# Accumulating writes of expert jobs that wait for lower-numbered experts instead of for every job before

**Trace summary.** How to read it: one execution, slowest core, us unless ns; L and a number is a source line. 1 busy time by engine, 2 the same in 40 slices (tenths; PEclk the granted TensorE clock), 3 DMA queues, 4 the chain that set the end, 5 groups by cost and what they waited for, 6 DMA issues and landing times. The chain is left out here.

```text
span 1394.2 us, 24186 instructions
## 1 busy us (share of the span) xinstructions
PE 1117.1 (80%) x6053; PEld 762.3 (55%) x6054; DVE 792.1 (57%) x1891; ACT 438.5 (31%) x820; POOL 769.1 (55%) x995
## 2 busy tenths in 40 slices
PE   2688732699999999817999999999429999999994
PEld 2576511466666666514556655665216766666663
DVE  1465474588888888626777888776222222222221
ACT  0343300222222212113655665654203222222221
POOL 1255631266566666523656887887734555555553
PEclk7799965899999999966999999999759999999997
DMA  8456422211111100024566655762203443333332
GB/s 150 157 204 216 176 72 49 55 34 46 42 26 45 45 23 0 1 64 96 149 161 152 154 161 149 172 153 77 64 14 54 63 61 58 55 57 56 57 58 30
DMA packets 140983, 120.50 MB, mean 86 GB/s; under 512 B 61329, under 2 KB 124818, under 8 KB 140930
## 3 DMA queue, kind: packets, MB, share of 16 engines
q1 hardware_dynamic: 78690, 75.31, 20.9%
q0 software_dynamic: 22848, 33.48, 11.6%
q10 hardware_dynamic: 39392, 11.08, 3.8%
HBM read 78.68 MB, written 40.73 MB: 86 GB/s over the span
## 5 line engine op out<-in xcount | busy, mean ns | idle before, releaser
L1394 DVE TENSOR_REDUCE c_negmax<-c_ps_s 128x2 f32<-128x512 f32 x256 | 164.4, 682 | 44.7 <-PE c_ps_s L1594 44.1
L1804 POOL DMA_INDIRECT out_dram<-e_y,e_row x71 | 112.0, 1578 | 133.5 <-DMA out_dram<-e_y,e_row 111.2
L1920 PE MATMUL e_ps_h<-w,e_xT 128*128 x568 | 184.2, 468 | 1.5 <-ACT e_xT L1826 1.5
L925 PE MATMUL f_ps_h<-guT,b_qT 128*128 128x352 f32 x512 | 164.2, 476 | 3.8 <-ACT b_qT L772 3.7
L1357 ACT ACTIVATE c_probs<-c_ps_t 128x1024 f32<-128x1024 f32 x128 | 131.1, 1024 | 106.3 <-PE c_ps_t L1606 105.1
L1619 PE MATMUL c_ps_o<-c_probs,c_va 128*32 128x256 f32 x1024 | 122.1, 385 | 11.7 <-POOL c_probs L1174 11.7
L1920 PEld LDWEIGHTS e_ps_h<-w,e_xT 128*128 128x128 f32 x568 | 103.2, 192 | 49.7 <-issue 4.0
L925 PEld LDWEIGHTS f_ps_h<-guT,b_qT 128*128 128x128 f32 x512 | 97.9, 196 | 58.6 <-issue 10.4
L936 PE MATMUL f_ps_d<-dnT,f_hqT 128*128 128x256 f32 (+1 forms) x384 | 97.3, 396 | 17.6 <-DVE x L843 15.7
L1937 PE MATMUL e_ps_y<-w,e_gT 128*128 (+1 forms) x426 | 105.6, 384 | 3.6 <-DVE e_y L1861 3.6
L1592 PE MATMUL c_ps_s<-c_kst,c_qst 96*128 96x256 bf16 x512 | 98.8, 285 | 7.7 <-DVE c_negmax L1394 4.1
(11 more groups left out here) (284 smaller groups left out, 2199.1 us busy)
## 6 DMA issues: line engine op xcount, KB each, us to landing
k_parts<-a_kp POOLq DMA_DIRECT2D x16, 384.0 KB, 3.1
c_kst<-k_parts SPq DMA_DIRECT2D x32, 192.0 KB
q_parts<-c_qp SPq DMA_DIRECT2D x16, 384.0 KB, 9.7
c_qst<-q_parts SPq DMA_DIRECT2D x32, 192.0 KB
w<-in_L_ffn_w_dram ACTq DMA_DIRECT2D x8, 704.0 KB, 5.3
a_x<-in_x_dram SPq DMA_DIRECT2D x16, 256.0 KB, 3.8
a_ctx<-in_ctx_dram SPq DMA_DIRECT2D x16, 256.0 KB, 4.7
a_ck<-in_ctx_heads_dram SPq DMA_DIRECT2D x16, 256.0 KB, 3.2
```

The lines of the kernel that those rows point to most:

```text
L925: a = nc.tensor.matmul(ps_h[:, q, 0:HALF], qT[:, p, t, c], k.guT[:, c, q * HALF:(q + 1) * HALF], start=(c == 0), stop=(c == CH - 1))
L1394: nc.vector.tensor_reduce(negmax[:, h], ps_s[:, j].rearrange("p (t s) -> p t s", t=TT), X, ALU.max, negate=True).then_inc(max_done, 1)
L1804: pool.indirect_dma_start(out, bass.IndirectOffsetOnAxis(ap=row[:, p:p + 1], axis=0), yt[:, p], None, compute_op=ALU.add).then_inc(added, 16)
L1920: m = nc.tensor.matmul(ps_h[:, p, q, 0:EF], xT[:, p, c], w1[:, bass.ds(off + (c * 2 * EF + q * EF), EF)], start=(c == 0), stop=(c == CH - 1))
```

**Starting point.**

| what | value |
|---|---|
| time, median of 3 runs (lowest, highest) | 1393.69 us (1390.83, 1395.09) |
| profiled execution: time, span | 1395.8 us, 1394.2 us |
| mean granted TensorE clock | 0.911 |
| PE busy | 1117.1 us, 80% |
| DVE busy | 792.1 us, 57% |
| POOL busy | 769.1 us, 55% |
| POOL, scatter of the expert stage, 71 times | 1578 ns each, 112.0 us; idle before it 133.5 us |
| first, last scatter issued | 1058.2 us, 1386.1 us into the span |

**Task.**

```python
probs = jax.nn.softmax(x @ router_weight, axis=-1)
_, topk_idx = jax.lax.top_k(probs, K)                      # K = 2 of E = 8
routing_map = jax.nn.one_hot(topk_idx, E, dtype=probs.dtype).sum(axis=1)
local_probs = probs * routing_map
y1, y2 = jnp.split(jnp.einsum('th,ehf->tef', x, w1), 2, axis=-1)
o = jnp.einsum('tef,efh->teh', silu(y1) * y2, w2)
out = jnp.einsum('teh,te->th', o, local_probs)             # added to x
```

**Change tried.**

`dve_jobs` also computes, for each job, how many jobs belong to lower-numbered experts (for an empty job: how many jobs are before it), splits that number into jobs of even and odd number, and keeps each, times 16 and at least 16, in `k.job_after`. The semaphore `added` becomes one for each parity, as the buffers are. The scatter itself no longer waits for other scatters. The copy to the buffer waits, from job 4 on, for the earlier scatters of its own parity and, with a count loaded into a register, for those of the other parity that belong to lower-numbered experts. The first four jobs wait for all before them. On VectorE two more steps are unrolled ahead of its loop.

```diff
@@ dve_jobs
+                share, first, beyond, halves = (sb("t_" + n, [1, JOBS + 1] + z) for n, z in (
+                    ("share", [EXPERTS]), ("first", []), ("beyond", []), ("halves", [2])))
...
                 v.tensor_copy(k.job_expert[:], place[:])
+                v.tensor_tensor(share[:], past[:], tiles[:].unsqueeze(1).to_broadcast(shape), ALU.mult)
+                v.tensor_copy(beyond[:], past[:, :, EXPERTS - 1])
+                dve.drain()
                 v.tensor_tensor(past[:], past[:], rest[:].unsqueeze(1).to_broadcast(shape), ALU.mult)
...
                 v.tensor_copy(k.job_row[:], place[:])
+
+                v.tensor_reduce(first[:], share[:], X, ALU.add)
+                dve.drain()
+                v.tensor_tensor(place[:], k.job[:], first[:], ALU.subtract)
+                dve.drain()
+                v.tensor_tensor(place[:], place[:], beyond[:], ALU.mult)
+                dve.drain()
+                v.tensor_tensor(first[:], first[:], place[:], ALU.add)
+                dve.drain()
+                v.tensor_scalar(place[:], first[:], 0.5, -0.25, ALU.mult, ALU.add)
+                dve.drain()
+                v.tensor_scalar(place[:], place[:], ROUND_INT, None, ALU.add)
+                dve.drain()
+                v.tensor_scalar(place[:], place[:], -ROUND_INT, None, ALU.add)
+                dve.drain()
+                v.tensor_copy(halves[:, :, 1], place[:])
+                v.tensor_tensor(halves[:, :, 0], first[:], place[:], ALU.subtract)
+                dve.drain()
+                v.tensor_scalar(halves[:], halves[:], 16.0, 16.0, ALU.mult, ALU.max)
+                dve.drain()
+                for q in range(2):
+                    v.tensor_copy(k.job_after[:, q], halves[:, :, q])
@@ stage_experts
-        added = sem("e_added")
+        added = [sem("e_added0"), sem("e_added1")]
@@ gpsimd
                 def scatter(i, p, n):
                     pool.wait_ge(y_out, n + 1)
-                    after(pool, added, n * 16)
                     pool.sem_inc(k.taken, 1)
                     pool.indirect_dma_start(out, bass.IndirectOffsetOnAxis(ap=row[:, p:p + 1], axis=0), yt[:, p], None,
-                                            compute_op=ALU.add).then_inc(added, 16)
+                                            compute_op=ALU.add).then_inc(added[p], 16)
...
-                pool.wait_ge(added, 16 * JOBS)
-                pool.sem_inc(k.taken, 1)
+                for p in range(2):
+                    pool.wait_ge(added[p], 16 * ((JOBS + 1 - p) // 2))
+                    pool.sem_inc(k.taken, 1)
@@ vector
                 def y_evac(n, i, p):
+                    if isinstance(n, int) and n < 4:
+                        for q in range(2):
+                            after(dve, added[q], 16 * ((n + 1 - q) // 2))
+                    else:
+                        others = dve.value_load(k.job_after[0:1, 1 - p, bass.ds(n, 1)], min_val=16, max_val=8 * (JOBS + 1))
+                        dve.wait_ge(added[p], i * 16)
+                        dve.sem_inc(gate_seen, 1)
+                        dve.wait_ge(added[1 - p], others)
+                    dve.sem_inc(gate_seen, 1)
                     dve.wait_ge(y_done, n + 1)
-                    after(dve, added, n * 16 - 16)
...
-                for n in range(4):
+                for n in range(6):
                     step(n, n // 2, n % 2)
-                with dve.Fori(0, (JOBS - 7) // 2) as i:
+                with dve.Fori(0, (JOBS - 9) // 2) as i:
                     for p in range(2):
-                        step(i * 2 + 4 + p, i + 2, p)
+                        step(i * 2 + 6 + p, i + 3, p)
```

More of the change, by code:

```diff
@@ L1998, in xattn_ffn @@
         k.job_row = sb("job_row", [1, JOBS + 1], I32)
+        k.job_after = sb("job_after", [1, 2, JOBS + 1], I32)
         k.tokens = sb("tokens", [P, JOBS + 1, LINE], I32)
```

**Outcome.** New time over old: 0.9834, so faster.

The changed kernel takes 1369.84 us (median of 4 runs, 1365.38 to 1371.83) against 1392.53 us before (median of 4 runs); the ratio is 0.9834, 95% interval 0.9807 to 0.9861, some 23 us less.

A forecast was written before the change was run, and what follows sets the result against it. The prediction took the expert stage's scatters, one behind another, to bound the kernel. It summed 27.7 (cadence) + 3 (end) - 3 (counting) to about 28 us less, 1366 us, range 1356 to 1382.

The forecast's parts named there:

- TensorE would go to 4.22 us a job: Expert stage: freed of the serial scatters, TensorE becomes the bound, at its unhindered 4.22 us for each job.
- a chain that carries two jobs for each landing: Expert stage: scatter n waits only for scatter n-2, whose buffer is refilled, so each landing serves two jobs.
- a wait at a change of expert costs some tenths of a us which the buffers take up: Expert stage: where the expert changes, VectorE waits for the scatter before, some tenths of a us against 4.22, absorbed by buffers.
- the term of 27.7: Expert stage: the last job's transposes start at 1347.6 instead of 1375.25 us, about 27.7 us earlier.
- the end would give 3 us: After the last transposes: 4 to 5 us less without queued scatters, less 1 to 2 for serial empty jobs; 3 net.
- the 6 us: End of the stage: without the queue, the last scatter starts about 6 us after the last transposes, instead of 10.9.
- the counting would cost 3 us: Before the stage: about fifteen added VectorE operations, an estimated 4.5 us, part perhaps hidden behind table writes; 3 us cost.
- overlapping scatters might take turns in the DMA engines: Rival, expert stage: accumulating writes and gathers take turns, cadence stays, 4.5 us of counting is left: 1398 us; slower given 0.06.

**Why the prediction was right in its time and off in its terms.**

**The main cause.** The kernel got faster because the landing of one scatter (the DMA that adds a job's 128 rows to the output) no longer has to come before the issue of the next: from first to last scatter the kernel before needed 327.9 us, 4.68 us a job, which were 3.8 us from issue to landing and some 0.85 us until the next issue; the changed kernel needs 303.1 us, 4.33 a job, and TensorE's 4.22 us a job is what now bounds it. As the 3.8 us alone are less than 4.22, it was the 0.85 us behind each landing that made the chain the longer one, and landings need hardly overlap now. Two runs show it from both sides. With that wait alone put back on GpSimd, and everything else of the change kept, the kernel took 1397.43 us against 1386.02 of the kernel before on the same chip, so that the whole gain of 23 us was gone; the 11 us beyond that come mostly from the places where VectorE's copy waits for the landing too and so stands in the chain, 5.45 us from scatter to scatter. With every job made to wait for all jobs before it on VectorE, the chain grew to 5.41 us a job and the time to 1441.83 us, in a single run.

**That TensorE would go to 4.22 us a job: right for most jobs.** TensorE is busy for 49.63 of 50 us in the later windows (46.50 before), and most jobs are 4.22 us apart. The forecast took 4.22 us for every job, which gave 27.7 us less between the transposes of the second job and those of the last; it measured 23.4. Its picture, a chain that carries two jobs for each landing, was not needed: ten of 70 issues come ahead of the landing before them.

**That a wait at a change of expert costs some tenths of a us which the buffers take up: wrong.** This is the step that failed. In the timeline of the changed kernel, with the transposes of g (the hidden layer's result) of two jobs one after the other, the scatters, and the copy and output matmuls between them:

```profile
1163.08 1.58 POOL L1830 DMA_INDIRECT out_dram<-e_y,e_row  x1 [0.66 <-issue]
...
1165.29 0.49 PE L1964 MATMUL e_ps_g<-ident,e_g 128*128 128x128 f32 x3
...
1167.23 0.16 DVE L1895 COPY e_row<-tokens 128x1 int32 x1 [1.93 <-DMA out_dram<-e_y,e_row]
...
1168.21 1.46 PE L1972 MATMUL e_ps_y<-w,e_gT 128*128 x6
...
1168.57 1.58 POOL L1830 DMA_INDIRECT out_dram<-e_y,e_row  x1 [1.93 <-DVE e_y L1896]
...
1169.76 0.54 PE L1964 MATMUL e_ps_g<-ident,e_g 128*128 128x128 f32 x3
...
1171.75 1.58 POOL L1830 DMA_INDIRECT out_dram<-e_y,e_row  x1 [0.30 <-issue]
```

Landing, copy and issue stand in series there, so two scatters are 1168.57 - 1163.08 = 5.49 us apart, well over 4.22 (the next follows after 3.18, one of the ten that come ahead of the landing), and the buffers take up only part of it: TensorE's step is 1169.76 - 1165.29 = 4.47 us instead of 4.22. The seven changes of expert lengthen two steps each by 0.23 to 0.70 us in all, together 3.1 us. The first four jobs wait for all before them too, which the forecast left out: their steps of 5.83, 4.78 and 4.34 us cost 2.3 us more. With 5.4 us of such waits, the term of 27.7 could not be had; the last two steps, 3.99 and 3.46 us, give 1.0 back, which leaves 23.4 (27.7 - 5.4 + 1.0 = 23.3). With the odd jobs sent to rows of their own, which leaves their rows out of the sum but needs none of these waits, nearly every step was 4.22 us and the kernel ran at 0.9731 of the kernel before instead of 0.9834.

**That the end would give 3 us: too large, it gave 1.3.** The three empty jobs at the end wait for all before them, as forecast, but at a higher price than that of the old chain, whose last two scatters (the first line is of the kernel before, the others of the changed one) were 1386.14 - 1381.61 = 4.53 us apart:

```profile
1381.61 1.55 POOL L1804 DMA_INDIRECT out_dram<-e_y,e_row  x1 [2.98 <-DVE e_y L1861]
```

```profile
1351.72 1.55 POOL L1830 DMA_INDIRECT out_dram<-e_y,e_row  x1 [3.58 <-DVE e_y L1896]
1355.57 0.15 DVE L1895 COPY e_row<-tokens 128x1 int32<-128x1 int32 x1 [4.65 <-DMA out_dram<-e_y,e_row]
1355.64 0.41 DVE L1896 COPY e_y<-e_ps_y 128x256 f32<-128x256 f32 x1
1356.85 1.55 POOL L1830 DMA_INDIRECT out_dram<-e_y,e_row  x1 [3.58 <-DVE e_y L1896]
...
1360.78 0.15 DVE L1895 COPY e_row<-tokens 128x1 int32<-128x1 int32 x1 [4.73 <-DMA out_dram<-e_y,e_row]
```

They are 5.13 to 5.21 us apart: the copy used to run beside the wait of the scatter ahead of it, and is now between two scatters. The forecast had the last scatter start about 6 us after the last transposes without a queue, and 1 to 2 us later for the empty jobs; it starts 9.5 us after them. With the odd jobs sent to rows of their own it started 4.1 us after them, so the waits cost 5.4 us and not 1 to 2, and the 6 us, a figure that the forecast worked out from no row, was too large.

**That the counting would cost 3 us: too large, about half a us.** This is the added work on VectorE that counts, for each job, the jobs it has to wait for. It was 4.4 us of work, as estimated at 4.5: the last operation of the job lists ended at 1029.9 us before and ends at 1034.4 us now. But the expert stage had been waiting for something else. Of the kernel before, the end of the lists and the first index of the next stage:

```profile
1029.73 0.18 DVE L1520 CAST job_row<-t_place 1x72 int32<-1x72 f32 x1
...
1037.64 0.15 DVE L1867 COPY e_idx<-tokens 128x1 int32<-128x1 int32 x1 [7.73 <-DMA tokens<-table]
```

And of the changed kernel:

```profile
1034.15 0.29 DVE L1547 CAST job_after<-t_halves 1x72 int32<-1x72 f32 x2
...
1038.49 0.15 DVE L1902 COPY e_idx<-tokens 128x1 int32<-128x1 int32 x1 [4.05 <-DMA tokens<-table]
```

VectorE's wait shrank from 7.73 to 4.05 us and took in most of the counting. From the first operation of the lists to the first index it was 14.15 and 14.06 us in the two profiled kernels without the counting and 14.50 to 14.84 us in the four with it, so 0.6 us on average. What held the stage before is argued only: the last table writes were issued until 1029.3 us, and the stage reads that table.

**That overlapping scatters might take turns in the DMA engines, so that nothing is gained: it did not come about, and it was hardly put to the test.** The ten scatters issued ahead of the landing before them landed in 3.78 to 3.95 us, as the others did. But they came at most 0.74 us ahead, and by the trace's packet records a scatter's first row moves 2.15 us after its issue begins, so the rows of two scatters never moved at the same time. Of the 3.8 us GpSimd's issue takes 1.58, and 2.2 follow. The Trainium skill, "DMA: Bandwidth & Descriptors", section "Anatomy of one DMA — SWDGE (gpsimd) path", puts a fixed cost of about 2 us on a transfer issued from GpSimd, most of it the wait until the target memory has confirmed the last byte. The trace has a similar sum but not that share: the packet of the last row ends 0.35 us before the landing (median in both kernels).

**A rival that the profile left open** was that TensorE waited for gathers, which stand behind the blocked scatter in GpSimd's queue. With each gather moved ahead of that scatter in the kernel before, the time was 1390.85 us against 1386.02: no gain, and 4.64 us a job against 4.68, far from 4.22.

The total, 1366 us forecast and 1369.84 measured, is close in part by luck, as terms missed in opposite directions: the waits that remain and the end cost some 6 us more than forecast, the counting some 2 us less.

**What to carry to other kernels.**

A write that must land before the next one starts is a chain of latencies: 3.8 us of landing plus 0.85 us of restart made 4.68 us a job while the DMA engines were busy for 0.35 of the time. Cutting the order down to where rows can really meet gained 23 us; moving other work ahead of the wait, the gathers here, gained nothing. What remains of such a wait is cheaper at the issue than ahead of the copy: the same dependence cost about 4.65 us from scatter to scatter with the copy beside it and 5.1 to 5.5 us with the copy in series. That the changed kernel would gain by moving its remaining waits there is argued only; no run moved them. The order itself can't just be dropped: the Trainium skill, "DMA: Bandwidth & Descriptors", section "Rules for kernel authors", says that an accumulating DMA reads its target and writes it later, and that another write in between is lost; no run here shows such a loss.

**What the runs showed of the hardware that was not expected.**

Short pauses of TensorE went with a fall of its clock to half. In the run with the order put back on GpSimd, TensorE stood for 2.71 us ahead of six output matmuls at 1090.47 us, which then took 2.92 us; in the windows around it the granted clock was 1.00 (2.4 GHz), 0.50 (1.2 GHz) and 1.00 again. Columns as in the windows above, the clock third from the end:

```profile
1080.00:1089.00 9.00, 7.76 (x35) 5.39 (x34) 1.75 (x6) 2.57 (x8) 5.12 (x4) 1.00 0.43 65
1091.00:1096.00 5.00, 5.00 (x13) 3.56 (x12) 1.28 (x5) 0.54 (x2) 2.94 (x3) 0.50 0.39 60
1098.00:1108.00 10.00, 10.00 (x49) 7.59 (x49) 3.36 (x13) 3.21 (x10) 5.12 (x4) 1.00 0.37 57
```

The same six matmuls took 1.46 us ahead of it. The next transposes of g came 8.50 us after those before them, and then 6.05 us, where 4.22 is usual. TensorE paused so at each of the seven changes of expert of that run, for 1.57 to 3.31 us, and each time the granted clock was 0.50 during the pause or soon behind it. It counts for little there, because the scatters set the pace. The kernel before shows it too, near its end:

```profile
1372.54 2.92 PE L1937 MATMUL e_ps_y<-w,e_gT 128*128 x6 [2.57 <-DVE e_y L1861]
```

In the changed kernel TensorE's pauses up to the empty jobs are 0.73 us at most, and the granted clock is 1.00 from 1060 to 1355 us.
